# Attention and quantised feed-forward on one core: inverses of block scales moved to GpSimd, earlier weight loads, last-step changes, and row-maximum scores issued ahead of exponential scores

## The edit

- Inverses of the block exponents of `u` and `y` in the main loop are computed on GpSimd, by subtraction from a constant tile, right before the scaling that uses them, and not on VectorE.
- The load of weight chunk n + 3 is issued at the beginning of the step on ScalarE's queue, before its first exponential, and not after `weights_abs` in the middle of the step.
- The weight exponents have four buffers in place of three.
- For tiles whose down projection ends in steps 64 to 69, the residual is added from PSUM by VectorE; ScalarE's copy and GpSimd's add are gone for them. In the steps from `LONE` on one normalisation stands before `silu_gate` on ScalarE.
- The statistics of the second norm of the first and the last batch: VectorE adds epsilon and makes the shift in one instruction for both row tiles; GpSimd keeps the power.
- In each quarter of a step TensorE issues the scores for the maximum first and those for the exponential second; the rotation of the three banks follows that order.

```diff
--- before.py
+++ after.py
@@ -78,6 +78,7 @@
              {"y": LONE + 5, "max": LONE + 5, "y8": LONE + 5, "yq": LONE + 6, "h": LONE + 7})
 W_STEPS = range(FIRST, FIRST + 24)
 LATE = 2
+SHORT = (0, B - 1)
 DOWN_SCALE = -32.0
 
 
@@ -153,9 +154,10 @@
         late_x = xr[:, B - LATE:B].rearrange("p b c e -> p (b c e)")
         wnat = [late_x[:, CH * i:CH * i + CH] for i in range(2)] + [sb("wspare", [P, CH], F32)[:, :]]
         winv = [sb(f"winv{i}", [P, WB], F32) for i in range(2)]
-        wexp = [sb(f"wexp{i}", [P, WB], F32) for i in range(3)]
+        wexp = [sb(f"wexp{i}", [P, WB], F32) for i in range(4)]
         wmax = sb("wmax", [P, WB], F32)
         wtop = sb("wtop", [P, WB], F32)
+        utop = sb("utop", [P, NBK], F32)
 
         scores_ps = [ps(f"scores{i}", [P, 2 * S]) for i in range(3)]
         gate_ps = ps("gate_ps", [P, IB])
@@ -326,7 +328,7 @@
 
         def by_vector(v):
 
-            return v + LAG_DOWN + 1 >= LONE
+            return v + LAG_DOWN + 1 >= STEPS
 
         def chunk(s, lag):
 
@@ -370,7 +372,7 @@
         s_bank, s_before, in_bank = {}, {}, {}
         for s in range(FIRST, LAST):
             for n in range(4):
-                for kind, g in (("exp", stage(s, LAG_EXP)), ("max", stage(s, 0))):
+                for kind, g in (("max", stage(s, 0)), ("exp", stage(s, LAG_EXP))):
                     if g is not None:
                         unit = (kind, 4 * g + n)
                         i = len(s_bank) % len(scores_ps)
@@ -474,12 +476,18 @@
             pool.wait_ge(va_one, 1)
             pool.wait_ge(half_set, 1)
             gp.memset(wtop[:, :].bitcast(U32), (254 + 2) << 23).then_inc(top_set, 1)
-            pool.wait_ge(top_set, 1)
+            gp.memset(utop[:, :].bitcast(U32), (254 - 4) << 23).then_inc(top_set, 1)
+            pool.wait_ge(top_set, 2)
 
             def scale_u(s):
 
                 v = stage(s, LAG_FFN + 1)
                 if v is not None and v < STEPS - 1:
+                    if s < LONE:
+                        pool.wait_ge(u_exped, v + 1)
+                        pool.wait_ge(u8_done, v)
+                        gp.tensor_tensor(u_inv[:, :].bitcast(U32), utop[:, :].bitcast(U32), u_exp[v % 2][:, :].bitcast(U32),
+                                         ALU.subtract).then_inc(u_inved, 1)
                     pool.wait_ge(u_inved, v + 1)
                     pool.wait_ge(u8c_done, v)
                     gp.tensor_tensor(blocks(u8), blocks(u[v % 2]), spread(u_inv[:, :]), ALU.mult, saturate=False).then_inc(u8_done, 1)
@@ -488,6 +496,11 @@
 
                 t = norm(s, "y8")
                 if t is not None:
+                    if t < NC * (B - 1):
+                        pool.wait_ge(y_exped, t + 1)
+                        pool.wait_ge(y8_done, t)
+                        gp.tensor_tensor(y_inv[:, :].bitcast(U32), utop[:, :].bitcast(U32), y_exp[:, :].bitcast(U32),
+                                         ALU.subtract).then_inc(y_inved, 1)
                     pool.wait_ge(y_inved, t + 1)
                     pool.wait_ge(y8c_done, t)
                     gp.tensor_tensor(blocks(y8), blocks(y), spread(y_inv[:, :]), ALU.mult, saturate=False).then_inc(y8_done, 1)
@@ -495,7 +508,11 @@
             def second_scale(s):
 
                 b = second_stats(s)
-                if b is not None:
+                if b in SHORT:
+                    pool.wait_ge(l2_veps, b + 1)
+                    pool.wait_ge(l2_done, NC * b)
+                    gp.tensor_tensor(rstd2[:, :], veps2[:, :], neghalf[:, :], ALU.pow).then_inc(l2_rstd, 1)
+                elif b is not None:
                     pool.wait_ge(l2_aggr, NC * (b + 1))
                     gp.tensor_scalar(veps2[:, :], meanvar2[:, :, 1], EPS, None, ALU.add).then_inc(l2_veps, 1)
                     pool.wait_ge(l2_veps, b + 1)
@@ -558,7 +575,7 @@
                     pool.wait_ge(w_exp, n + 1)
                     if n >= 2:
                         pool.wait_ge(w_norm, n - 1)
-                    gp.tensor_tensor(winv[n % 2][:, :].bitcast(U32), wtop[:, :].bitcast(U32), wexp[n % 3][:, :].bitcast(U32),
+                    gp.tensor_tensor(winv[n % 2][:, :].bitcast(U32), wtop[:, :].bitcast(U32), wexp[n % 4][:, :].bitcast(U32),
                                      ALU.subtract).then_inc(w_inv, 1)
                     pool.wait_ge(w_inv, n + 1)
                     if n >= 2:
@@ -567,7 +584,7 @@
                 n = chunk(s, 2)
                 if n is not None:
                     pool.wait_ge(w_clipped, n + 1)
-                    gp.tensor_tensor(blocks(wq[n % 3]), blocks(wq[n % 3]), spread(wexp[n % 3][:, :]), ALU.mult).then_inc(w_scaledback, 1)
+                    gp.tensor_tensor(blocks(wq[n % 3]), blocks(wq[n % 3]), spread(wexp[n % 4][:, :]), ALU.mult).then_inc(w_scaledback, 1)
                 second_scale(s)
                 restore_u(s)
                 add_down(stage(s, LAG_DOWN + 2))
@@ -591,7 +608,6 @@
                 add_heads(uses[1])
                 restore_y(s)
                 restore_u(s)
-                add_down(stage(s, LAG_DOWN + 2))
                 scale_y(s)
                 second_scale(s)
 
@@ -710,9 +726,6 @@
                     if n >= 1:
                         act.wait_ge(w_rounded, n)
                     sc.activation(wabs[:, :], wy[n % 2], ACT.Abs, scale=MAG).then_inc(w_abs, 1)
-                    if n + 3 < NCHUNK:
-                        act.wait_ge(w_max, n + 1)
-                        load_weights(n + 3)
 
             for n in range(3):
                 load_weights(n)
@@ -723,6 +736,11 @@
                               ACT.Copy, scale=0.0, bias=1.0).then_inc(k_ones, 1)
             for s in range(FIRST, LONE):
                 uses = extra_uses(s)
+                n = chunk(s, 1)
+                if n is not None and n + 3 < NCHUNK:
+                    act.wait_ge(w_norm, n + 1)
+                    act.wait_ge(w_max, n + 1)
+                    load_weights(n + 3)
                 exps(s, 0)
                 copy_down(s)
                 tanh_gate(s)
@@ -777,8 +795,11 @@
                                       ACT.Copy).then_inc(va_set, 1)
             for s in range(LONE, LAST):
                 attended(s)
+                if s == LATE_NORM[0]["y"]:
+                    normalise(s)
                 silu_gate(s)
-                normalise(s)
+                if s != LATE_NORM[0]["y"]:
+                    normalise(s)
                 copy_h(s)
                 copy_u(s)
 
@@ -838,9 +859,9 @@
                 n = chunk(s, 0)
                 if n is not None:
                     dve.wait_ge(w_max, n + 1)
-                    if n >= 3:
-                        dve.wait_ge(w_scaledback, n - 2)
-                    exponent(wexp[n % 3][:, :], wmax[:, :]).then_inc(w_exp, 1)
+                    if n >= 4:
+                        dve.wait_ge(w_scaledback, n - 3)
+                    exponent(wexp[n % 4][:, :], wmax[:, :]).then_inc(w_exp, 1)
 
             def weights_add(s):
                 n = chunk(s, 1)
@@ -904,13 +925,14 @@
                     dve.wait_ge(uq_done, vb - 1)
                     exponent(u_exp[vb % 2][:, :], late_max).then_inc(u_kept, 1)
 
-            def inverse_u(s):
-
-                vb = stage(s, LAG_FFN + 1)
-                if vb is not None:
-                    dve.wait_ge(u_exped, vb + 1)
-                    dve.wait_ge(u8_done, vb)
-                    inverse(u_inv[:, :], u_exp[vb % 2][:, :], 4).then_inc(u_inved, 1)
+            def add_residual(s):
+
+                v = stage(s, LAG_DOWN + 1)
+                if v is not None and v % NB == NB - 1 and by_vector(v):
+                    xt = xr[:, v // NB // NC, v // NB % NC]
+                    dve.wait_ge(down_done, v + 1)
+                    dve.wait_ge(out_done, v // NB)
+                    ve.scalar_tensor_tensor(xt, down_ps, DOWN_SCALE, xt, ALU.mult, ALU.add).then_inc(out_done, 1)
 
             def second_stats_rows(s):
 
@@ -930,6 +952,19 @@
                     for c in range(NC):
                         dve.wait_ge(l2_stats, NC * bs + c + 1)
                         ve.bn_aggr(meanvar2[:, c], stats2[:, c]).then_inc(l2_aggr, 1)
+                    if bs in SHORT:
+                        dve.wait_ge(l2_aggr, NC * (bs + 1))
+                        dve.wait_ge(l2_rstd, bs)
+                        ve.tensor_scalar(veps2[:, :], meanvar2[:, :, 1], EPS, None, ALU.add).then_inc(l2_veps, 1)
+
+            def second_shift(s):
+
+                bs = second_stats(s)
+                if bs in SHORT:
+                    dve.wait_ge(l2_aggr, NC * (bs + 1))
+                    dve.wait_ge(l2_rstd, bs + 1)
+                    dve.wait_ge(l2_done, NC * bs)
+                    ve.scalar_tensor_tensor(shift2[:, :], meanvar2[:, :, 0], -1.0, rstd2[:, :], ALU.mult, ALU.mult).then_inc(l2_shift, NC)
 
             def multiply_gate(s):
 
@@ -977,19 +1012,12 @@
                     dve.wait_ge(yq_done, t)
```

(28 more changed lines are left out.)

## The program it belongs to

```python
x = x + cross_attention(layernorm(x), ctx, ctx)  # 32 query heads, 8 key/value heads of 16, softmax over 256 keys
h = layernorm(x)
# q_act: blocks of 32 share a power-of-two scale from the block's largest magnitude,
#        elements are rounded to a small float and clipped to 7.5; q_w: the same for weights, clipped to 6
gate = q_act(h) @ q_w(w_gate).T
up = q_act(h) @ q_w(w_up).T
x = x + q_act(silu(gate) * up) @ q_w(w_down).T
```

## Baseline

| what | value |
|---|---|
| median of 3 runs | 549.53 us (547.21 to 551.63) |
| profiled execution, its own time | 549.76 us |
| its span | 547.8 us |
| busy over the span: PE, DVE, ACT, POOL | 453.9, 481.5, 363.3, 342.0 us |
| busy in 40 to 110 us: PE, DVE, ACT, POOL | 41.96, 67.82, 41.50, 51.48 us of 70, granted clock 0.71 |
| busy in 250 to 320 us: PE, DVE, ACT, POOL | 68.45, 65.53, 50.42, 42.64 us of 70, granted clock 1.00 |
| busy in 490 to 548 us: PE, DVE, ACT, POOL | 46.94, 41.85, 23.46, 39.43 us of 58, granted clock 0.97 |
| chain that ended last, by engine | PE 40%, DVE 19%, issue 16%, POOL 13%, ACT 4%, DMA 3% |

### Its profile

The page is one execution under the profiler, slowest core; times in us unless marked ns, Lnnn a source line. Parts: engine busy times, 40 slices in busy tenths (PEclk is TensorE's granted clock), DMA queues, the critical chain, the costliest instruction groups (busy, mean ns, idle before and its releaser), DMA issues.

```text
span 547.8 us, 10593 instructions
## 1 busy us (share of the span) xinstructions
PE 453.9 (83%) x3306; PEld 237.7 (43%) x3360; DVE 481.5 (88%) x961; ACT 363.3 (66%) x665; POOL 342.0 (62%) x416
## 2 busy tenths in 40 slices
PE   0525466768788999999999999999999999898995
PEld 0213233334344554555455555555554545443442
DVE  5888999999988999889899999899989897667775
ACT  7647546687877867786787668776766676774342
POOL 6888676767543556656646655565556656557773
PEclk9999655888899999999999999999999999999899
DMA  6399579671937633691549082808455000000001
GB/s 239 132 202 256 145 147 127 198 175 40 90 87 94 60 29 93 108 83 27 118 84 108 4 136 50 83 4 151 47 63 60 20 3 22 20 2 21 20 19 40
DMA packets 62263, 46.70 MB, mean 85 GB/s; under 512 B 4096, under 2 KB 52992, under 8 KB 62208
## 3 DMA queue, kind: packets, MB, share of 16 engines
q1 hardware_dynamic: 54800, 32.52, 39.3%
q10 hardware_dynamic: 7408, 13.50, 8.1%
HBM read 33.55 MB, written 12.06 MB: 83 GB/s over the span
## 4 chain that ended last, share of the span: by engine, by line
PE 40%; DVE 19%; issue 16%; POOL 13%; ACT 4%; DMA 3%; POOLq 0%; DVEq 0%; ACTq 0%
PE wabs L1181 7%; PE wabs L1252 6%; PE up_ps L1238 6%; PE scores L1120 5%; DVE nm L814 5%; PE scores L1101 5%; POOL ffn L514 4%; PE gate_ps L1203 4%; DVE ffn L859 3%; DVE wmax L790 3%; POOL ffn L485 2%; DMA xr<-in_L_ffn_w_up 2%; DVE ffn L851 2%; PE abank L1152 2%; POOL ffn L493 2%
## 5 line engine op out<-in xcount | busy, mean ns | idle before, releaser
L814 DVE TENSOR_REDUCE nm<-scores 128x2 f32<-128x512 f32 x256 | 173.5, 684 | 15.6 <-PE scores L1101 14.8
L615 ACT ACTIVATE pt<-scores 128x512 f32<-128x512 f32 x256 | 151.9, 598 | 47.4 <-PE scores L1120 45.7
L1101 PE MATMUL scores<-kT,qT 96*128 96x256 bf16 x512 | 104.5, 289 | 17.8 <-DVE nm L814 9.8
L485 POOL TENSOR_TENSOR ffn<-ffn,u_inv 128x512 fp8e4<-128x512 f32 x63 | 66.1, 1049 | 80.5 <-DVE u_inv L800 80.4
L1120 PE MATMUL scores<-qT,kT 99*128 99x512 bf16 x256 | 100.1, 395 | 11.3 <-DVE nm L814 10.6
L514 POOL TENSOR_TENSOR ffn<-ffn,u_exp 128x512 bf16<-128x512 fp8e4 x63 | 66.0, 1047 | 28.4 <-DVE ffn L873 25.8
L1101 PEld LDWEIGHTS scores<-kT,qT 96*128 96x128 bf16 x512 | 48.1, 102 | 67.0 <-ACT pt L615 16.5
L1252 PE MATMUL wabs<-wT,ffn 128*128 128x512 bf16 x242 | 64.3, 383 | 3.3 <-ACT ffn L685 2.3
L1238 PE MATMUL up_ps<-wT,ffn 128*128 128x512 bf16 x232 | 62.7, 383 | 2.3 <-DVE ffn L961 1.0
L1203 PE MATMUL gate_ps<-wT,ffn 128*128 128x512 bf16 x246 | 63.9, 378 | 0.5
L1181 PE MATMUL wabs<-pt,va 128*32 128x256 f32 x880 | 58.9, 384 | 4.8 <-ACT ffn L685 2.4
(11 more groups left out here) (96 smaller groups left out, 814.7 us busy)
## 6 DMA issues: line engine op xcount, KB each, us to landing
qT<-q_scratch SPq DMA_DIRECT2D x96, 128.0 KB, 6.3
q_scratch<-qTs SPq DMA_DIRECT2D x8, 960.0 KB, 5.7
xr<-in_x SPq DMA_DIRECT2D x8, 512.0 KB, 7.1
out<-xr SPq DMA_DIRECT2D x16, 256.0 KB, 2.8
xr<-in_L_ffn_w_gate ACTq DMA_DIRECT2D x6, 512.0 KB, 4.2
kT<-q_scratch SPq DMA_DIRECT2D x48, 64.0 KB, 6.7
xr<-in_L_ffn_w_up ACTq DMA_DIRECT2D x5, 512.0 KB, 4.5
xr<-in_L_ffn_w_down ACTq DMA_DIRECT2D x5, 512.0 KB, 4.8
```

The source lines that it names most:

```text
L485: gp.tensor_tensor(blocks(u8), blocks(u[v % 2]), spread(u_inv[:, :]), ALU.mult, saturate=False).then_inc(u8_done, 1)
L615: sc.activation(pt[g % 2][:, tc, hp * 512:hp * 512 + 512], s_bank["exp", 4 * g + n][:, :], ACT.Exp, scale=float(D) ** -0.5).then_inc(exp_d ...
L814: ve.tensor_reduce(nm[:, b % 2, c, h:h + 2], scores, AX.X, ALU.max, negate=True).then_inc(max_done, 1)
L1101: last = te.matmul(s_bank["max", 4 * g + n][:, j * S:j * S + S], qT[b % 2][0:KROWS, G * kv + 2 * hp + j, c * P:c * P + P], kT[b % 3][0:KRO ...
```

## Expected

From 180 us on, VectorE and TensorE were taken to be near their limit, busy 65.53 and 68.45 of 70 us. The terms gave 549.5 - 10 = 539.5 us, put at 541.5 for the shared limit, range 532 to 551.

## On the chip

The edit cost 4.6% of the run time.

The changed kernel takes 575.64 us, the median of 4 runs (571.9 to 580.34), against 550.58 us for the kernel before beside it: a ratio of 1.0463, with a 95% interval of 1.0422 to 1.0505. It is 4.6% slower. The profiled execution took 571.9 us, its span is 570.0 us.

What follows compares the result with a forecast made beforehand.

Steps and rivals of the forecast that it cites:

- The gain and the cost of the new order cancel, 2 us each: Step quarters: 2 us gained by maximum scores not waiting, as much lost by exponential scores needing the previous quarter's maximum.
- One or two of the four exponential scores of every step wait 0.3 us for VectorE, up to 20 us in all: Rival: exponential scores behind untaken row maxima add up to 20 us, ending near 557 us; slower by over 1%: 0.13.
- Maximum units no longer wait for the latest exponential: Maximum scores in each quarter: waits of 4.6 us on TensorE and 9.1 us on VectorE behind it, counted as 2 us gained.
- Thirteen us leave VectorE, half of it counts: Main-loop inverses, about 13 us, move from VectorE to GpSimd; with TensorE nearly full, half was counted, 6 us.
- loads, exponents and last steps bring 4 more: Earlier weight loads 2.5 us, fourth exponent buffer 0.5 us, last steps with the short second norm together 1 us.

## Looking back

### Why the prediction was wrong

The prediction was 541.5 us, in a range of 532 to 551, and the kernel took 575.6 us.

**The main cause.** In each quarter of a step TensorE now issues the scores for the row maximum (a maximum unit) ahead of the scores for the exponential (an exponential unit), and the three score banks are handed out in that order. This quarter change makes most of the loss: alone on the kernel before it costs 3.95% (571.99 us against 550.59), while the other five changes alone gain 0.4% (548.0 us). Within it, the hand-out of the banks puts the new wait on TensorE. An exponential unit used to take the bank whose row maximum was two quarters old; now it takes that of the quarter just before, and TensorE stands still in front of it until VectorE has read that bank. With only this hand-out changed, and TensorE's instruction order as before, the kernel took 597.4 us, 8.1% more. In the changed kernel TensorE's idle time right before exponential units, waiting for VectorE, rose from 10.6 to 32.7 us, and the span rose by 22.2 us.

**The gain and the cost of the new order cancel, 2 us each.** This is the step that failed: the cost counted as 2 us was some 20. It was read from the wait that the old rule left, 10.1 us from 180 to 480 us, as if a tighter rule would add a fifth to it. Three things were wrong with that. Those 10.1 us were waits of TensorE's weight loads, 27 of them and none over 0.4 us; the matmuls behind them did not wait for VectorE at all there. They were few and short, as a row maximum had to be late by nearly two quarters to count. With the bank of the quarter before, it has to be late by about one, 1.6 us (280 us for 174 exponential units), and VectorE often is: in the changed kernel the maximum stands behind a gate product and a clip (1.60 us from the start of the scores' matmuls to the start of the reduction, in the instance at 350 us, 0.64 of it the clip's wait for GpSimd), and with the quarter change alone behind five other operations, 2.3 us, in an instance during the weight work. And the stretch left out the weight work, from 88 to 180 us, where the matmuls of exponential units already waited 10.6 us for VectorE. With the quarter change alone they waited 19.3 us there and 11.3 us from 180 to 480. Such a wait has to be got from the timeline, by moving the event and reading how late its releaser is, and not by scaling the old total.

**One or two of the four exponential scores of every step wait 0.3 us for VectorE, up to 20 us in all.** This rival, which the prediction named as the strongest, had the right link. Its 20 us lie near the 21.4 us of the quarter change alone, but by luck: 0.3 us in 64 steps is 19 us for one unit a step and 38 for two, while with the quarter change alone TensorE's matmuls waited 18 times from 180 to 480 us, 0.6 us each, and 17 times from 88 to 180, 1.1 us each. Its end, 557 us, was short, as it still had the gain of 10 us in it, and even its own terms give 559.5 (549.5 - 10 + 20). Slower by over 1% was given a chance of 0.13. The chain of waits of the kernel before would have given it more: from 270 to 300 us it runs through TensorE's matmuls alone, so a wait put on TensorE had nowhere to hide.

```profile
270.14 0.22 PE scores L1120
270.36 0.22 PE scores L1101 x2
270.71 1.07 PE wabs L1181 x16
271.78 0.32 PE scores L1120
272.10 0.22 PE scores L1101 x2
```

**Maximum units no longer wait for the latest exponential.** By the matmuls this holds, and the gain is small: the idle time of TensorE ahead of maximum units that ScalarE ended, 4.5 us before, is 1.1 us with the quarter change alone. But the 4.6 us that were to go were waits of the weight loads, and those rose, to 16.0 us; VectorE's 9.1 us of waiting for maximum scores rose too, to 12.2 us (each from 180 to 480 us). The issue order makes the full quarter change (572.0 us) cheaper than the bank order alone (597.4 us): TensorE's idle time for VectorE ahead of exponential units is 30.6 us in place of 44.9. The likely reason, not tested apart, is that a maximum unit issued first gives VectorE its scores a little sooner, and the exponential unit asks for the bank a little later. With the order changed but the banks as before, the tight link is the other one: TensorE's idle time for ScalarE ahead of maximum units went to 21.2 us, and the kernel took 562.2 us.

**Thirteen us leave VectorE, half of it counts, and loads, exponents and last steps bring 4 more: 10 us.** The direction was right, the size was not: the five changes alone gained 2.6 us. The loads of the weight chunks are issued sooner, but VectorE's wait for them was 7.3 us before and is 6.0 us with the five changes alone and 7.8 us in the changed kernel, where 2.5 us were to go. The inverses are gone from VectorE, but its clip now stands idle for 18.1 us in place of 10.3 and takes 3.8 us longer itself. It need not be GpSimd's new work that does this: with the row maximum cut to half the keys and the inverses left on VectorE, the clip stood idle for 18.9 us. VectorE comes to it sooner and waits there for GpSimd's scaling. And in the steady steps TensorE had little room: from 180 to 460 us it was busy for 274.4 of 280 us with the five changes and 272.2 before, and 175 exponential units started in place of 174. The stretch behind the last exponential unit became 0.7 us shorter.

**What stays open.** The two parts of the change do not add up: 572.0 us with the quarter change alone, less the 2.6 us that the other five gain, would be 569.4, and the changed kernel took 575.6. Some 1% more, little beyond the intervals of the measurements, appears only where both are in. In that kernel the chain of waits from 270 to 300 us runs more through GpSimd's scalings and VectorE's clip than through TensorE's matmuls, with the quarter change alone mostly through TensorE's, but no experiment shows that this is the cause. How much of the 3.95% would remain with an issue order changed and no bank tight was not measured: with three banks one of the two links is always tight. During the weight work, from 80 to 180 us, the issue order alone lost as many exponential units as the quarter change, 52 against 59; only in the steady steps do the banks stand out (173 and 167 against 174). Halving the reduction cut the cost of the quarter change only from 21.4 to 16.6 us, and moving two maxima up in VectorE's queue made both kernels slower and did not decide it. Nor is the clock taken out of the loss: from 110 to 180 us the quarter change alone had a granted clock of 0.87 in place of 0.93, while TensorE was busy for 50.33 us in place of 54.95, and from 80 to 180 us the bank order alone had 0.70 in place of 0.84, which is in its 8.1%.

The Trainium skill says, in Perfetto Trace Analysis, section Matmuls, that independent matmul groups should rotate through PSUM banks so that emptying one overlaps the next group's matmuls. This case's traces agree: VectorE's 173.5 us of row maxima run beside TensorE's matmuls, which in the kernel before stood idle ahead of exponential units for only 10.6 us because of them. They add the point that decided here: both kernels rotate through the same three banks, and the overlap is set by which unit held the bank before, one quarter or two ago.

### What to carry to other kernels

When two kinds of tile share a ring of buffers, swapping their order changes who waits for whom: with an odd number of buffers and the two kinds in turn, a unit's predecessor is of the other kind and at another distance. Write that table for both orders, and put the slower and less regular reader (here VectorE, with a long in-order queue) at the long distance and the quick one (here ScalarE) at the short. A total of waits under a loose rule says little of the waits under a tighter one; read from the timeline how late the releaser is.

### What the hardware showed beyond that

VectorE's clip of 128x1024 bf16 took 420 ns on average in the kernel before. When the second and the third row maximum of a step were moved up in VectorE's queue, the same 24 clips took 1425 ns on average. Fourteen of them began 0.04 to 0.05 us after a scaling on GpSimd and took 2.14 to 2.15 us; the other ten ran beside none of GpSimd's scalings of the weights and took 0.41 to 0.42 us. One of the fourteen, in the timeline of that kernel:

```profile
119.62 1.91 POOL L566 TENSOR_TENSOR ffn<-xr,winv 128x1024 f32<-128x1024 f32 x1
119.67 2.14 DVE L865 TENSOR_SCALAR ffn<-ffn 128x1024 bf16<-128x1024 bf16 x1
```

The clip began 0.05 us after GpSimd's operation and ended 0.28 us after it. The Trainium skill says in SBUF — State Buffer, section SBUF: two separate sides, that VectorE in a two-port mode and GpSimd share a port pair as an exclusive lock: whichever starts first holds it for its whole instruction, and the other blocks. The clip that ends just behind GpSimd's operation agrees. Moving an instruction in VectorE's queue can so cost more than its own wait: that kernel lost 6%, 34 us, with 24 us more of VectorE's time in these clips; how much of the loss the clips make was not tested apart.
